# Sharing the end of a mixture-of-experts layer between VectorE and TensorE, with an earlier start of its pairs and more filler matmuls

**Profiler page.** How to read it: one execution, slowest core, us unless ns; L and a number is a source line. 1 busy time by engine, 2 the same in 40 slices (tenths; PEclk the granted TensorE clock), 3 DMA queues, 4 the chain that set the end, 5 groups by cost and what they waited for, 6 DMA issues and landing times.

```text
span 343.6 us, 6073 instructions
## 1 busy us (share of the span) xinstructions
PE 300.3 (87%) x1569; PEld 241.3 (70%) x1574; DVE 230.5 (67%) x793; ACT 179.6 (52%) x536; POOL 120.5 (35%) x136
## 2 busy tenths in 40 slices
PE   1994758799969999999979358999999999989996
PEld 1783646598847777779867325688888787868874
DVE  4799998938362343333488676478877878767666
ACT  3768847581035454555167601477666567665310
POOL 1114233600255324443023002765552056656400
PEclk9998765999999999999999856799999999999999
DMA  8893000298322211112994100332221012222296
GB/s 246 262 410 149 0 0 3 91 395 321 111 82 73 60 34 54 54 64 80 404 458 159 63 0 15 107 91 81 78 80 46 0 64 93 93 84 86 84 371 235
DMA packets 15312, 44.51 MB, mean 130 GB/s; under 512 B 3120, under 2 KB 9520, under 8 KB 14640
## 3 DMA queue, kind: packets, MB, share of 16 engines
q1 hardware_dynamic: 9200, 30.67, 23.5%
q0 software_dynamic: 4608, 12.59, 11.5%
q10 hardware_dynamic: 1472, 0.87, 1.0%
HBM read 34.68 MB, written 9.44 MB: 128 GB/s over the span
## 4 chain that ended last, share of the span: by engine, by line
PE 71%; DVE 12%; DMA 6%; issue 4%; POOL 2%; ACT 2%; SPq 1%; DVEq 0%; ACTq 0%; POOLq 0%
PE bank L1421 55%; PE bank L1418 11%; DMA space<-results 3%; PE bank L1662 2%; PE bank L1746 2%; DMA space<-in_ctxt 2%; PE bank L1733 1%; POOL xr L523 1%; DVE space L921 1%; DVE amq L875 1%; SPq L437 1%; DMA space<-ln_rows,token_i 1%; DVE space L959 1%; DMA results<-space,result_i 1%; ACT ln L554 1%
## 5 line engine op out<-in xcount | busy, mean ns | idle before, releaser
L1421 PE MATMUL bank<-space 128*128 (+4 forms) x650 | 158.9, 385 | 2.6 <-DVE space L952 1.4
L1421 PEld LDWEIGHTS bank<-space 128*128 128x128 f32 (+1 forms) x650 | 110.0, 185 | 26.6 <-issue 3.0
L484 POOL DMA_INDIRECT space<-ln_rows,token_i x48 | 45.7, 952 | 79.3 <-PE bank L1418 29.3
L1257 DVE SCALAR_TENSOR_TENSOR space<-space,keep,bank 128x256 f32 x86 | 41.3, 480 | 40.1 <-PE bank L1421 24.4
L491 POOL DMA_INDIRECT results<-space,result_i x48 | 46.8, 975 | 54.8 <-DVE space L1257 54.5
L1418 PE MATMUL bank<-cst,space 128*128 128x128 f32 (+1 forms) x269 | 51.2, 286 | 14.9 <-DMA space<-in_ctxt 7.1
L1418 PEld LDWEIGHTS bank<-cst,space 128*128 128x128 f32 (+1 forms) x269 | 36.2, 147 | 27.0 <-issue 10.9
L692 ACT ACTIVATE space<-space 128x128 f32<-128x128 f32 x71 | 22.1, 311 | 40.6 <-DVE space L1277 40.5
L1277 DVE TENSOR_SCALAR space<-bank 128x256 f32<-128x256 f32 x71 | 30.2, 426 | 13.2 <-PE bank L1421 10.7
L659 ACT COPY space<-space 128x256 f32 x84 | 34.7, 413 | 0.2
L698 ACT COPY space<-bank 128x128 f32<-128x128 f32 (+1 forms) x86 | 24.7, 288 | 19.3 <-PE bank L1418 18.6
(11 more groups left out here) (202 smaller groups left out, 409.9 us busy)
## 6 DMA issues: line engine op xcount, KB each, us to landing
space<-in_w SPq DMA_DIRECT2D x1, 6528.0 KB, 21.1
space<-in_w SPq DMA_DIRECT2D x1, 6144.0 KB, 19.2
space<-results SPq DMA_DIRECT2D x8, 512.0 KB, 7.6
space<-in_gu SPq DMA_DIRECT2D x1, 3520.0 KB, 11.2
ln_rows<-ln SPq DMA_DIRECT2D x8, 256.0 KB, 11.1
space<-results SPq DMA_DIRECT2D x8, 256.0 KB, 4.5
space<-in_dn0a SPq DMA_DIRECT2D x1, 1408.0 KB, 15.4
xr<-in_x SPq DMA_DIRECT2D x4, 256.0 KB, 5.8
```

Of the source, the lines that this page charges most:

```text
L484: nc.gpsimd.indirect_dma_start(xg[:, j % RING, :], None, ln_rows[f], bass.IndirectOffsetOnAxis(ap=token_i[:, j:j + 1], axis=0)).then_inc(i ...
L1257: nc.vector.scalar_tensor_tensor(out_tile, out_tile, keep[:, s:s + 1], bank[6 + s % 2][:, 0:D], ALU.mult, ALU.add).then_inc(t_y[f], 1)
L1421: return nc.tensor.matmul(dst, lhsT, rhs, start=start, stop=stop)
```

**Old kernel.**

- median of three runs: 346.4 us
- the profiled execution's own time: 345.43 us
- its span in the profile: 343.6 us
- TensorE (PE) busy: 300.3 us (87%)
- VectorE (DVE) busy: 230.5 us (67%)
- ScalarE (ACT) busy: 179.6 us (52%)
- GpSimd (POOL) busy: 120.5 us (35%)

**Task.**

```python
x = x + jnp.tanh(g_xattn[0]) * _L0_xattn_ref(_layernorm(x), fside, ctx)   # quantised linears
# first mixture of experts: 8 experts, 2 chosen, hidden 176, shared expert of 352
gates = jax.nn.softmax(xf @ router_w.T, axis=-1)
topv, topi = lax.top_k(gates, 2)
y += silu(xf @ wg[e]) * (xf @ wu[e]) @ wd[e] * g[e]      # for the chosen experts
shared = silu(xf @ sg) * (xf @ su) @ sd
x = x + jnp.tanh(g_ffn[0]) * (routed + shared)
x = x + jnp.tanh(g_xattn[1]) * _L1_xattn_ref(_layernorm(x), ctx, Wq, bq, Wk, bk)
# second mixture: 32 experts, 4 chosen, hidden 128, shared expert of 128
scores = jnp.sqrt(jax.nn.softplus(flat @ router_w.T)); top_k(scores + bias, 4)
x = x + jnp.tanh(g_ffn[1]) * (routed + shared)
```

**Patch.** There are three parts. First, the diagonals in `BY_PE[0]` go from 16 to 10: VectorE adds the sum and both rows of the two tiles of the first batch, and one of the two rows of the tiles of the second batch, all ahead of the first batch's statistics; TensorE adds what is left. Second, packed tiles 0 and 1 of the first mixture are turned in bank 6 and not in banks 0 and 1, so they no longer wait for VectorE to empty those; VectorE empties the first of them ahead of the pair tables, and clears the padding of `hid` sooner. Third, filler matmuls are added in the second router: 8 behind the router's own, 24 behind `softplus_ready`, and 12 instead of 10 behind the choices.

```diff
-BY_PE = [[(t, j) for t in range(NT) for j in range(2)],
+BY_PE = [[(t, j) for t in range(TPB, NT) for j in range(t < 2 * TPB, 2)],
          [(t, j) for t in range(NT) for j in range(2 if t % 2 else 1, F1_CHOSEN)]]
-WARM_TILES = 10
+WARM_TILES = 12
+        def turned_tile(F, i):
+            return bank[6][:, 0:D] if not F.f and i < EARLY else bank[i % 2][:, 0:D]
...
             def add_results(b):
-                dve.wait_ge(sums_psum[0], TPB * (b + 1))
+                if b == 0:
+                    dve.wait_ge(t_y_psum[0], F0.pairs + TPB)
+                    for t in range(TPB):
+                        last_added[t] = tick(nc.vector.scalar_tensor_tensor(xr[:, t, :], sum_of(0, t), gate[:, 2:3], xr[:, t, :],
+                                                                            ALU.mult, ALU.add))
+                    for j in range(F0.chosen):
+                        for t in range(TPB):
+                            dve.wait_ge(in_yk[0][t], 16)
+                            dve.wait_ge(dve_chain, last_added[t])
+                            ins = nc.vector.scalar_tensor_tensor(xr[:, t, :], yk[0][:, t, j, :], prob_g[:, j, t:t + 1],
+                                                                 xr[:, t, :], ALU.mult, ALU.add)
...
+                    last_added.clear()
+                    for t in range(TPB, 2 * TPB):
+                        add_rows(F0, t)
+                    return
+                dve.wait_ge(sums_psum[0], TPB * b)
                 for t in range(TPB * b, TPB * b + TPB):
                     add_sums(F0, t, 2)
...
             front_hidden(F0, 6)
+            add_front(F0, 0, 2)
             keep_pairs(F0)
-            add_front(F0, 0, 2)
             front_hidden(F0, 7)
+            nc.vector.memset(hid[:, :, F0.hidden:], 0.0).then_inc(hid_padded, 1)
             add_front(F0, 1, 2)
             add_front(F0, 2, 2)
-            nc.vector.memset(hid[:, :, F0.hidden:], 0.0).then_inc(hid_padded, 1)
             add_front(F0, 3, 2)
...
                     if EARLY <= i < F.packed:
+                        if not f and i < 2 * EARLY:
+                            pe.wait_ge(x_done, X_DONE(0, 0) + TPB * (i - EARLY + 1))
                         turn_tile(F, i)
...
-                for t in range(NT):
+                for t in range(0 if f else TPB, NT):
                     pe.wait_ge(in_yk[f][t], 16)
...
                 if i == 6:
-                    pe.wait_ge(x_done, X_DONE(0, 0) + 2)
                     turn_tile(F0, 0)
                 if i == 7:
-                    pe.wait_ge(x_done, X_DONE(0, 0) + 4)
+                    pe.wait_ge(t_xT_kept[0], 1)
                     turn_tile(F0, 1)
...
+            keep_busy(8, 3)
             pe.wait_ge(softplus_ready, 2)
+            keep_busy(24, 3)
             place_choices(F1)
             keep_busy(WARM_TILES)
```

More of the change, by code:

```diff
@@ L647, in keep_tile @@
                 act.wait_ge(t_xT_psum[F.f], i + 1)
-                nc.scalar.copy(xy[:, D * (i + 1):D * (i + 2)], bank[i % 2][:, 0:D]).then_inc(t_xT_kept[F.f], 1)
+                nc.scalar.copy(xy[:, D * (i + 1):D * (i + 2)], turned_tile(F, i)).then_inc(t_xT_kept[F.f], 1)
             def stage_first(F):
                 act.wait_ge(t_xT_psum[F.f], 1)
-                nc.scalar.copy(xT[:, 0, :, :].rearrange("p c s -> p (c s)"), bank[0][:, 0:D]).then_inc(t_xT[F.f], 1)
+                nc.scalar.copy(xT[:, 0, :, :].rearrange("p c s -> p (c s)"), turned_tile(F, 0)).then_inc(t_xT[F.f], 1)
             def stage_tile(F, s, tiles):
@@ L739, in _ @@
                     keep_tile(F0, 0)
+                    keep_tile(F0, 1)
                     act.wait_ge(pairs_known, 2)
@@ L742, in _ @@
                 if i == 7:
-                    keep_tile(F0, 1)
                     stage_tile(F0, 1, tiles0)
@@ L1294, in add_sums @@
             def add_sums(F, t, g):
-                dve.wait_ge(sums_psum[F.f], t + 1)
+                dve.wait_ge(sums_psum[F.f], t + 1 if F.f else t + 1 - TPB)
                 after(dve, dve_chain, last_added.get(t, 0))
@@ L1301, in add_results @@
             def add_results(b):
-                dve.wait_ge(sums_psum[0], TPB * (b + 1))
+                if b == 0:
[9 more added lines that the diff above has]
+                                                                 xr[:, t, :], ALU.mult, ALU.add)
+                            if j == 0:
+                                last_added[t] = tick(ins)
+                            else:
+                                ins.then_inc(x_done, 1)
+                    last_added.clear()
[3 more added lines that the diff above has]
+                dve.wait_ge(sums_psum[0], TPB * b)
                 for t in range(TPB * b, TPB * b + TPB):
@@ L1670, in turn_tile @@
                 for c in range(DC):
-                    ins = turn(bank[i % 2][:, P * c:P * c + P], xg[:, i % RING, P * c:P * c + P], ident)
+                    ins = turn(turned_tile(F, i)[:, P * c:P * c + P], xg[:, i % RING, P * c:P * c + P], ident)
                 ins.then_inc(t_xT_psum[f], 1)
```

**Estimate beforehand.** Short chains between TensorE and VectorE, not TensorE's work, were taken to set the time where the change acts. Gains of 1.0 + 0.6 + 1.9 = 3.5 us gave 342.9 us, range 340.4 to 345.3 us.

**Effect.** Run time went down by 1.5%.

The changed kernel took 341.5 us (median of 4 runs, 340.82 to 341.94), the kernel before 346.45 us in the same comparison: a ratio of 0.9854, with a 95% interval of 0.9832 to 0.9876. The profiled execution after took 341.57 us with a span of 339.7 us; the one before took 345.43 us with 343.6 us.

A forecast was written before the change was run, and what follows sets the result against it.

The forecast's parts named there:

- the three places: Where gains were expected: the front's end (1.0 us), the first layer's end (0.6 us) and the second router (1.9 us).
- four terms of the sum: Gains of 1.0 us at the front's end, 0.6 at the sums, and two in the second router, together 1.9.
- The term for that start: Front's end: bank 6 removes TensorE's wait, the clearing comes some 2 us sooner; the first pair loop gains 1.0 us.
- The 1.64 us wait of the first turn: Front's end: TensorE waits 1.64 us for VectorE before the first turn; bank 6 was to remove that.
- The term for the sums: First layer's end: VectorE starts its eight additions, 3.5 us, near 164.4; statistics start near 168.0 instead of 168.6, gaining 0.6 us.
- The first term of the fillers: Second router: 32 fillers hold TensorE's clock at 2.4 GHz, so the choice matmuls return about 0.7 us sooner.
- Its second term: Second router: the 3.82 us of row matmuls no longer end after VectorE's own work, a gain of 1.2 us.
- The other side that I named: Second attention: idle TensorE falls to 1.2 GHz, fillers fail afterwards; about 4 us lost against 3 gained, 347.5 us; slower 0.06.

**Why the prediction was right, and where its sum was not.**

I forecast 342.9 us with a range of 340.4 to 345.3, and the kernel took 341.5 us. Direction, order of size and the three places were right. The gain was 4.95 us by the medians instead of 3.5. Two of the four terms of the sum were mis-sized, in opposite directions: the start of the first pair loop was put at 1.0 us and gave 2.41, the return of the row matmuls was put at 1.2 us and gave nothing. With 0.63 us at the sums and 0.62 at the choices, the stages that the change acts on give 3.66 us, and that this lies so near to 3.5 is in part luck, as the two errors all but cancel.

**The main cause is the earlier start of the first pair loop.** The first loop matmuls come 6.88 us behind the same small matmul of the pair tables instead of 9.35 us, a gain of 2.47 us, of which 2.41 are left at the loop's end; the two traces lie 3.94 us apart. With only the parts of the change that act there (VectorE empties a bank ahead of the pair tables and clears the padding sooner, and the first two tiles are turned in bank 6) the start is at 6.88 us as well. This ranking is by the traces. The whole times, 0.48% for these two parts, 0.38% for the fillers alone and 0.25% for the sharing of the sums alone, have intervals of 0.2 to 0.3% to either side and don't rank the three; they add up to 1.11% of the 1.46%.

**The term for that start, 1.0 us, was too small.** The forecast named the wait ahead of the first turn and the clearing of the padding, said rightly that TensorE's front matmuls would bound the start once both were out of the way, and gave 1.0 us without working it out. What it did not have is the reading of the loop's table of experts into registers, which TensorE's instruction stream does behind the clearing. In the kernel before, the stream was held until VectorE had cleared the padding at 99.62 us, and the next matmuls came 0.98 us later, at 100.60 us. After the change the clearing ends at 97.59 us, the last front matmuls run from 97.47 to 98.60 us, and the turns behind them show no gap. That this time is the reading is argued from the code and from its constancy: with the clearing moved alone the turns on either side of the reading start 0.92 us apart, with VectorE's new order alone 0.93 us, and with bank 6 alone the turn comes 0.98 us behind the clearing. No run left the reading out. The page "Advanced Engine Details and Errata" of the Trainium skill, section Sequencer Loop, says that engine instructions are pushed into a queue and that a control instruction starts executing in the sequencer's own code, while other engine instructions can be read and queued. The traces agree with the first part: matmuls that were queued before the reading run on during it. They show nothing of the last: the turn behind the reading uses nothing of what is read, and still came 0.93 us behind the one ahead of it with the new order alone.

Four runs take the start apart. The clearing moved alone gave 0.98 us, VectorE's whole new order (that and the earlier emptying of the first bank) 1.75 us, and the order and bank 6 together 2.47 us. Bank 6 alone gave 0.08 us. The 1.64 us wait of the first turn, which I named as removed by bank 6, was not a cost by itself: without it TensorE waited 1.67 us at the next instruction for the last front step.

**The term for the sums, 0.6 us, was right.** The forecast counted eight additions by VectorE, 3.5 us, ahead of the first statistics. They start 0.63 us sooner against the last loop work. I did not see what stood in it: the additions for the second batch wait twice for rows from DRAM (0.23 and 0.18 us) and stand ahead of the first statistics. With the second batch left to TensorE, and nothing else of the change in the kernel but the sharing, the statistics came 2.66 us behind the loop instead of 3.80, and the next layer's first addition 12.50 us behind it, against 13.30 us in the changed kernel. So the sharing pays for the first batch, and the rows that VectorE takes of the second cost 0.80 us of it. TensorE's own adding was forecast to fall from 7.07 to 4.4 us and fell to 4.96, off the path as forecast.

**The first term of the fillers, 0.7 us, was right.** The clock stayed at 2.4 GHz through the stretch where it had been at 1.2 GHz, and VectorE's wait for the choice matmuls fell from 1.28 to 0.66 us. With the fillers alone in the kernel the same 0.62 us appeared; in that trace the clock was at 0.50 from 194 to 196 us in spite of them, but at 1.00 again when the choice matmuls ran, at about 202 us.

**Its second term, 1.2 us, was nothing.** I said that the row matmuls (32 matmuls of 64 columns, whose result VectorE needs next) would no longer end behind VectorE's work. They take 3.82 us in both kernels, and VectorE waits 1.20 us for them in both. In the kernel before, 11 of them start in the microsecond at a clock of 1.00 and 11 in the next at 0.52; their 32 weight loads take 3.59 us, 0.11 us each, in both. So the loads pace them and not the clock. The page "TensorE: Matmul & The Clock Gate" of the Trainium skill, section on LDWEIGHTS, gives a weight load of 128 columns 128 / 1.2 = 107 ns; the traces agree for these loads, with 112 ns at either clock. That the clock would fall again during the row matmuls was forecast, and it did (0.50 from 207 us on).

**What I left out** is 0.20 us in the second pair loop and 0.61 us behind it. The latter is the return of the last rows from DRAM: TensorE waited 0.51 us for them before, at 338.40 us, and has no such wait there now. No run tells whether these are the change or scatter: over nine profiles the second loop took 117.16 to 118.95 us and the stretch behind it 10.44 to 11.46 us. The medians differ by 4.95 us and the traces by 3.94; the time ahead of the change, which scatters by 3 us over the profiles, can account for that, but this was not separated.

**The other side that I named**, a fall of the clock in the attention because TensorE has its sums done sooner, is real, though it did not decide. It did not happen in the changed kernel's trace (1.00 from 172 to 186 us), nor in that with the second batch left to TensorE. It did in the trace with the sharing of the sums alone: the clock fell to 0.50 at 175 us, one batch's attention took 3.19 instead of 1.97 us, and 0.74 us won at the statistics had become 0.86 us lost at the first addition behind it. That is 1.60 us; the forecast had about 4 us, with the fillers failing besides.

**What to carry to other kernels.**

A wait in an instruction stream costs what stands behind it, also what no engine row shows: when a loop begins with reading a table into registers, give the last signal ahead of it early enough that the reading runs under matmuls already queued. The longest idle time ahead of an instruction isn't the price of its wait; ask which wait would end last once that one is gone. Before a clock is counted as time, look whether the same instructions run at the same rate at both clocks in the trace at hand; and a shorter TensorE stage ahead of a sparse one can cost the clock there, as it did in one of the three traces with the shared sums.

**What the runs showed that was not expected.**

- Reading eight entries of a table for TensorE shows as no row. When it isn't hidden, 0.92 to 0.98 us pass without a new matmul where the stream reads (97.01 to 97.94 us with VectorE's new order alone; 99.62 to 100.60 us before).
- Matmuls of 64 columns, each with a weight load of its own of 128 bf16 columns read with a stride, start 0.119 us apart (3.82 / 32) at a granted clock of 1.00 and of 0.50.
- Bank 6 for the turned tiles, alone, was 0.6% slower (348.3 against 346.46 us), with a trace that shows nothing of it but is of the fastest of the ten executions; with VectorE's new order the kernel was 0.48% faster than before. This stays open.
- At the second loop's start the clock comes back at a moment that isn't tied to the loop: the loop's table of experts is written at 215.51 us before and at 215.20 us in the run with the order and bank 6, yet the clock is at 1.00 from 220 us in the one and at 0.50 until 221 us in the other, whose second loop took 118.95 us against 118.15.
